# Attentions of a batch planned as six prioritized streams in place of one slot per unit

## The diff under test

Only the plan's order changes; the functions that issue instructions are the same. The slots go. The attentions of a batch become six streams: reads of keys and queries, rows (`neg_rows`), ends of units, joins, first passes and second passes. At each step the plan takes the first stream in that order whose next piece can start by its clock; when the first passes' place is more than LEAD = 2.0 units ahead of the second passes' place, second ones are asked before first ones. The read of unit u waits for the second pass of unit u-3 (three buffers of queries), and for the last units for the end of the second pass whose keys it overwrites; keys and queries of a unit are fetched together. Stores now have a time at which a read may follow, readiness can be a function asked at each step, and the constants by which the scan is woven in are 683 and 300 instead of 677 and 306. The diff is cut to its core.

```diff
-SCAN_LENGTH, ATTENTION_LENGTH, MIXTURE_LENGTH, SHARE = 235.0, 677.0, 306.0, 0.6
-HOP, EARLY, FETCHED, PACE = 0.15, 0.3, 4.0, 1.0
+SCAN_LENGTH, ATTENTION_LENGTH, MIXTURE_LENGTH, SHARE = 235.0, 683.0, 300.0, 0.6
+HOP, EARLY, FETCHED, STORED, LEAD, NEVER = 0.15, 0.3, 4.0, 3.2, 2.0, 1e9
@@ -85,17 +85,22 @@
-        now = clock.at["pe"]
-        able = [k for k in live if ready[k] <= now + EARLY]
-        n = min(able, key=lambda k: at[k] / tracks[k][1]) if able else min(live, key=lambda k: ready[k])
-        clock.at["pe"] = max(now, ready[n])
+        now, when = clock.at["pe"], {k: asked(ready[k]) for k in live}
+        able = [k for k in live if when[k] <= now + EARLY]
+        n = min(able, key=lambda k: at[k] / tracks[k][1]) if able else min(live, key=lambda k: when[k])
+        assert when[n] < NEVER
+        clock.at["pe"] = max(now, when[n])
-            yield step[0], min(ready[k] for k in live)
+            yield step[0], lambda: min((asked(ready[k]) for k in live), default=0.0)
+
+
+def asked(ready):
+    return ready() if callable(ready) else ready
...
-    def first_pass(self, b, s, n, fetched=0.0):
-        yield 0, fetched
-        q0 = n // G * QW
+    def groups(self, s, n):
+
+        for t in range(QT):
+            keys = n // G * QW + (t + 1) * P if s == SELF else S
+            per = 4 if keys <= BANK // 2 else 2 if keys <= BANK else 1
+            for j0 in range(0, HG, per):
+                yield t, j0, per, keys
+
+    def first_pass(self, b, s, n):
         behind = None
 
         def max_of(at):
             self.add("max", *at)
             return self.evict("dve", 0.2 + at[5] * at[6] / 1000, *at)
-        for t in range(QT):
-            keys = q0 + (t + 1) * P if s == SELF else S
-            per = 4 if keys <= BANK // 2 else 2 if keys <= BANK else 1
-            for j0 in range(0, HG, per):
...
+        for t, j0, per, keys in self.groups(s, n):
+            at = ("first", b, s, n, t, j0, per, keys)
+            self.add(*at)
+            self.fill(per * (keys / 2400 + 0.06 * (s == SELF)), *at)
+            self.firsts.setdefault((b, s, n), []).append(at)
+            if behind is not None:
+                max_of(behind)
+            behind = at
+            yield per * keys / 500, self.room()
         max_of(behind)
-        self.rows_ready[b, s, n] = self.work("dve", 1.4, "neg", b, s, n)
-        yield 1, self.room()
 
     def max_rows(self, b, s, n):
-        yield 0, self.rows_ready[b, s, n]
         for j0 in range(0, HG, 2):
             self.rows_ready[b, s, n] = self.through("act", "neg_rows", b, s, n, j0)
-        yield 1, self.room()
...
     def second_pass(self, b, s, n):
-        yield 0, self.rows_ready[b, s, n]
...
-        self.late = ("store", b, s, which, h, KD - 1)
+        self.late = ("store", b, s, which, h, KD - 1), done + STORED
 
     def store_late(self):
         if self.late is not None:
-            self.add(*self.late)
+            item, self.stored[self.late[0][1:5]] = self.late
+            self.add(*item)
             self.late = None
...
-    def ahead(self, s, n):
-
-        return n % G > 1 and (s == CROSS or n < G)
-
-    def slot(self, b, u, other=None, amount=0.0):
...
+
+
+    def after_done(self, b, *needs):
+
+        return lambda: 0.0 if all(self.done[b, of] >= n for of, n in needs) else NEVER
+
+    def reads(self, b):
+
+        units_free = {2 * UNITS - 4: 10, 2 * UNITS - 3: 12, 2 * UNITS - 2: 13, 2 * UNITS - 1: 14}
+        for u, (s, n) in enumerate(self.units):
+            free = max(u - 2, units_free.get(u, 0), UNITS if s == SELF and 2 <= n < G else 0)
+            sources = [(b, s, 1, n // G)] + [(b, s, 0, n // G)] * (s == SELF)
+            yield 0.0, lambda: 0.0 if (self.done[b, "second"] >= free
+                                       and all(key in self.stored for key in sources)) else NEVER
+            stored = max(self.stored[key] for key in sources)
+            if s == SELF:
...
+            self.add("fetch_q", b, s, n)
+            self.fetched[b, u] = max(self.clock.at["pe"], stored) + FETCHED
+
+    def first_stream(self, b):
+        for u, (s, n) in enumerate(self.units):
+            yield 0.0, lambda: self.fetched.get((b, u), NEVER)
+            steps = sum(1 for _ in self.groups(s, n))
+            for i, step in enumerate(self.first_pass(b, s, n)):
+                self.place["first"] = u + (i + 1) / (steps + 1)
+                yield step
+            yield 0.0, self.after_done(b, ("rows", u - 1))
+            self.rows_ready[b, s, n] = self.work("dve", 1.4, "neg", b, s, n)
+            self.place["first"] = u + 1
+            self.done[b, "first"] = u + 1
+            yield 1, self.room()
+
+    def row_stream(self, b):
+        for u, (s, n) in enumerate(self.units):
+            yield 0.0, lambda: max(self.rows_ready.get((b, s, n), NEVER), self.room())
+            self.max_rows(b, s, n)
+            self.done[b, "rows"] = u + 1
+            yield 1, 0.0
+
+    def second_stream(self, b):
+        for u, (s, n) in enumerate(self.units):
+            need = self.after_done(b, ("rows", u + 1), ("end", u - 1))
+            yield 0.0, lambda: max(need(), self.rows_ready.get((b, s, n), 0.0), self.room())
+            steps = sum(1 for k0, _ in BLOCKS[s] if s == CROSS or k0 < n // G * QW + QW)
+            for i, step in enumerate(self.second_pass(b, s, n)):
+                self.place["second"] = u + (i + 1) / (steps + 1)
+                yield step
+            self.place["second"] = u + 1
+            self.done[b, "second"] = u + 1
+            yield 0, self.room()
+
+    def end_stream(self, b):
+        for u, (s, n) in enumerate(self.units):
+            yield 0.0, lambda: self.pv_ready.get((b, s, n), NEVER)
+            yield from self.finish(b, s, n)
+            self.done[b, "end"] = u + 1
+
+    def join_stream(self, b):
+        yield 0.0, lambda: 0.0 if all(("m_out", b, q) in self.uses for q in range(NQ // 2, NQ)) else NEVER
+        yield from self.join_cross(b, 1)
+        yield from self.split_cross(b, 1)
+        for h in range(2):
+            yield 0.0, self.after_done(b, ("end", G * (h + 1)))
+            yield from self.join_self(b, h)
+        yield 0.0, self.after_done(b, ("end", UNITS + G))
+        yield from self.join_mixture(b, 0)
+        yield from self.pieces(b, 0, 0, PIECES // 2)
+
+    def attentions(self, b):
+
+
+        self.units = [(s, n) for s in (CROSS, SELF) for n in range(UNITS)]
+        self.place = {"first": 0.0, "second": 0.0}
+        self.done.update({(b, of): 0 for of in ("first", "rows", "second", "end")})
         if 1 < b + 1 < B:
             self.add("x_load", b + 1)
-        yield from self.first_pass(b, CROSS, 0, self.clock.at["pe"] + FETCHED)
-        yield from self.max_rows(b, CROSS, 0)
+        streams = {"read": self.reads(b), "rows": self.row_stream(b), "end": self.end_stream(b),
+                   "join": self.join_stream(b), "first": self.first_stream(b), "second": self.second_stream(b)}
+        ready = {of: 0.0 for of in streams}
+        while streams:
+            now, when = self.clock.at["pe"], {of: asked(ready[of]) for of in streams}
+            order = [of for of in streams if of not in ("first", "second")]
+            passes = [of for of in ("first", "second") if of in streams]
+            if self.place["first"] > self.place["second"] + LEAD:
+                passes.reverse()
+            able = [of for of in order + passes if when[of] <= now + EARLY]
+            of = able[0] if able else min(order + passes, key=lambda k: when[k])
+            assert when[of] < NEVER
+            self.clock.at["pe"] = max(now, when[of])
+            step = next(streams[of], None)
+            if step is None:
+                del streams[of]
+            else:
+                ready[of] = step[1]
+                yield step[0], lambda: min((asked(ready[k]) for k in streams), default=0.0)
 
     def pieces(self, b, e, first, last):
         for i in range(first, last):
             self.add("piece", b, e, i)
             yield 3, self.clock.run("pool", 1.7, self.clock.run("act", 0.6))
-
-    def attentions(self, b, first=0):
-        joins = [itertools.chain(self.join_cross(b, 1), self.split_cross(b, 1)),
-                 self.join_self(b, 0), self.join_self(b, 1),
-                 itertools.chain(self.join_mixture(b, 0), self.pieces(b, 0, 0, PIECES // 2))]
-        portions = {0: (0, 8.0), 1: (0, 8.0), 2: (0, None), 4: (1, 5.0), 5: (1, 20.0), 6: (1, None),
-                    8: (2, 5.0), 9: (2, 20.0), 10: (2, None), 12: (3, 8.0), 13: (3, 8.0), 14: (3, 10.0), 15: (3, None)}
-        for u in range(first, 2 * UNITS):
-            n, amount = portions.get(u, (0, 0.0))
-            yield from self.slot(b, u, joins[n], 20.0 if amount is None else amount)
-            if amount is None:
-                yield from joins[n]
...
     def end_of_attentions(self, b):
         self.left = iter(())
```

(36 more changed lines are left out.)

## What the kernel has to compute

```python
x = x + ssm(_layernorm(x))         # rmsnorm, in_proj, gated scan over T (16 states), out_proj
x = x + cross(_layernorm(x), ctx)  # 16 heads of depth 16, 154 keys
x = x + block(_layernorm(x))       # _block_fwd

def cross(q, k):                   # _L0_xattn_ref, in short
    logits = jnp.einsum('bhqd,bhkd->bhqk', qh, kh) * scale
    weights = jax.nn.softmax(logits, axis=-1)
    attn = jnp.einsum('bhqk,bhkd->bhqd', weights, vh)
    return attn @ Wo + bo

def _block_fwd(x, ...):            # in short
    h = _ln(x, ln1_g, ln1_b)
    scores = jnp.where(causal, jnp.einsum('bhqd,bhkd->bhqk', q, k) / hd ** 0.5, -jnp.inf)
    a = jnp.einsum('bhqk,bhkd->bhqd', jax.nn.softmax(scores, axis=-1), v) @ Wo + bo + x
    h2 = _ln(a, ln2_g, ln2_b)
    mid = jax.nn.gelu(jnp.einsum('bsd,edf->bsef', h2, e_w1) + e_b1, approximate=False)
    eo = jnp.einsum('bsef,efd->bsed', mid, e_w2) + e_b2
    return jnp.einsum('bse,bsed->bsd', w, eo) + a     # w: softmax of the top 2 of 8 logits
```

## Baseline

| | before |
|---|---|
| timed executions, median (lowest to highest) | 3903.82 us (3898.26 to 3908.14) |
| profiled execution, its own time | 3903.03 us |
| its span in the trace | 3901.7 us |
| TensorE matmul busy | 3433.5 us, 88% |
| VectorE busy | 2115.2 us, 54% |
| ScalarE busy | 1329.5 us, 34% |
| GpSimd busy | 739.7 us, 19% |
| granted TensorE clock, mean | 0.917 of full speed |

### One profiled run, no edit

How to read it: one execution, slowest core, us unless ns; L and a number is a source line. 1 busy time by engine, 2 the same in 40 slices (tenths; PEclk the granted TensorE clock), 3 DMA queues, 4 the chain that set the end, 5 groups by cost and what they waited for, 6 DMA issues and landing times.

```text
span 3901.7 us, 48840 instructions
## 1 busy us (share of the span) xinstructions
PE 3433.5 (88%) x19713; PEld 2422.0 (62%) x19713; DVE 2115.2 (54%) x3890; ACT 1329.5 (34%) x1854; POOL 739.7 (19%) x601
## 2 busy tenths in 40 slices
PE   4678988899997888889999788889999888789998
PEld 3555554478875455458887455547887644447887
DVE  4565456556654455755765446655566544444554
ACT  1123333433322333343332333343332243343332
POOL 0021210022222021012233120102222211002331
PEclk9788899999998799989999889999999888889999
DMA  2011110011112111101112211101111211101111
GB/s 64 0 38 39 45 37 25 28 48 50 54 54 66 34 49 45 29 17 60 55 47 63 62 38 35 49 20 39 55 52 45 71 51 49 49 20 52 62 60 44
DMA packets 126083, 175.79 MB, mean 45 GB/s; under 512 B 19908, under 2 KB 88662, under 8 KB 125846
## 3 DMA queue, kind: packets, MB, share of 16 engines
q1 hardware_dynamic: 125858, 172.67, 15.2%
HBM read 148.47 MB, written 24.15 MB: 44 GB/s over the span
## 4 chain that ended last, share of the span: by engine, by line
PE 73%; DVE 12%; ACT 3%; issue 3%; DMA 1%; POOL 1%; SPq 1%; DVEq 0%; ACTq 0%; POOLq 0%
PE PS L1234 18%; PE PS L1248 17%; PE PS L892 7%; DVE mx L1738 6%; PE PS L1154 5%; PE PS L1133 5%; PE PS L1101 3%; PE PS L1182 3%; PE PS L1170 2%; PE PS L1162 2%; PE PS L1012 1%; PE PS L974 1%; PE PS L998 1%; PE PS L1116 1%; ACT qs L1356 1%
## 5 line engine op out<-in xcount | busy, mean ns | idle before, releaser
L1248 PE MATMUL PS<-mid,w 128*128 128x512 f32 x3072 | 779.0, 390 | 0.0
L1399 ACT ACTIVATE mid_in<-PS,eb 128x512 f32<-128x512 f32 x512 | 353.5, 691 | 968.4 <-PE PS L1234 968.3
L1248 PEld LDWEIGHTS PS<-mid,w 128*128 128x128 f32 x3072 | 577.6, 188 | 120.8
L1368 ACT ACTIVATE pt<-PS 128x1024 f32<-128x1024 f32 (+4 forms) x512 | 422.6, 863 | 524.2 <-PE PS L1136 266.3
L1881 DVE CAST mid<-mid_in 128x512 fp32r<-128x512 f32 x512 | 229.3, 448 | 557.7 <-ACT mid_in L1399 557.1
L1738 DVE TENSOR_REDUCE mx<-PS 128x4 f32<-128x616 f32 (+5 forms) x480 | 445.5, 959 | 132.5 <-PE PS L1105 86.6
L1133 PE MATMUL PS<-qs,keys 99*128 99x512 bf16 (+4 forms) x1024 | 302.1, 384 | 139.1 <-DVE mx L1738 80.7
L1883 DVE TENSOR_TENSOR mid<-mid_in,mid 128x512 fp32r<-128x512 f32 x512 | 383.2, 748 | 17.6
L1101 PE MATMUL PS<-keys,qs 96*128 96x154 bf16 (+4 forms) x1280 | 267.3, 323 | 86.7 <-DVE mx L1738 37.7
L1999 POOL TENSOR_TENSOR w<-w_in,w 128x512 fp32r<-128x512 f32 x128 | 212.3, 1660 | 535.0 <-ACT w L1391 535.0
L1133 PEld LDWEIGHTS PS<-qs,keys 99*128 99x128 bf16 (+1 forms) x1024 | 100.7, 111 | 271.5 <-DVE mx L1738 124.1
(11 more groups left out here) (243 smaller groups left out, 5138.8 us busy)
## 6 DMA issues: line engine op xcount, KB each, us to landing
w_in<-in_L_ffn_e_w SPq DMA_DIRECT2D x128, 256.0 KB, 2.8
w1a_in<-in_L_ffn_e_w SPq DMA_DIRECT2D x64, 256.0 KB, 2.7
w1b_in<-in_L_ffn_e_w SPq DMA_DIRECT2D x64, 256.0 KB, 3.4
keys<-k_store SPq DMA_DIRECT2D x48, 192.0 KB, 3.3
raw<-w_store SPq DMA_DIRECT2D x32, 256.0 KB, 3.4
oT<-w_store SPq DMA_DIRECT2D x32, 256.0 KB, 3.5
xq_store<-parts SPq DMA_DIRECT2D x16, 384.0 KB, 2.8
qs<-xq_store SPq DMA_DIRECT2D x32, 192.0 KB, 3.4
```

Of the source, the lines that this page charges most:

```text
L1248: m = nc.tensor.matmul(pair(use)[:, k * BANK:(k + 1) * BANK], w2[:, f, a, k * P:(k + 1) * P], mid[:, n % (LAG + 1), bb, :], start=(f == 0 ...
L1368: nc.scalar.activation(pt[0:ksz, index % 4, :, a:QW], pair(use).rearrange("p (j k) -> p j k", j=2)[0:ksz, :, a:QW], ACT.Exp, scale=SCALE). ...
L1399: nc.scalar.activation(mid_in[:, n % (LAG + 1), BANK:], PS[:, 6 + n % 2, :], ACT.Gelu, bias=eb1[:, e, f:f + 1]).then_inc(gelu_made, 1)
```

## Expected

The prediction took the attentions to be bound by short handovers TensorE waits for, no single engine being full. It summed 3904 - 58 + 24 = 3870 us, range 3805 to 3930 us.

## Timing with the edit

| | before | after |
|---|---|---|
| timed executions, median (lowest to highest) | 3905.98 us (3898.26 to 3915.99) | 3939.99 us (3933.81 to 3947.64) |
| profiled execution, its span | 3901.7 us | 3932.5 us |
| TensorE matmul busy | 3433.5 us | 3463.7 us |
| TensorE not busy (span less busy) | 468.2 us | 468.8 us |
| granted TensorE clock, mean | 0.917 | 0.910 |

A forecast was written before the change was run, and what follows sets the result against it.

The forecast's parts named there:

- handover and read waits: TensorE's attention waits: 57.7 us around rows, 9.0 us for queries, 20.1 us issue before first passes; some 87 us.
- what bounds the stretch: In the four attention stretches (2070 us) no engine is full, TensorE busy 84%; it waits for short handovers.
- The first term: Attentions: rows ready before their second pass in twelve of sixteen units; two thirds of 87 us back, 58 us.
- The second term: First passes' waits for maxima, PSUM pairs held by VectorE, should grow by a fifth, 24 us.
- The way to the other side: First passes crowd second ones out of three PSUM pairs; maxima waits grow 88 us, 3934 us; slower given 0.30.

The follow-up runs named there:

- both edits: Kernel after with the late units' lead cut to 1.0 and the stream of joins moved to last place: 3889.82 us, ratio 0.9960 to the kernel before.
- control: Kernel after with only the scan's two constants put back (677 and 306 for 683 and 300): 3929.82 us, ratio 1.0071 to the kernel before.

## Review

### Why the prediction was wrong

Forecast was 3870 us, from handover and read waits of 87 us of which two thirds would come back (58 us), less 24 us for more waiting on maxima. Measured were 3940 us, 34 more than before.

- **Right: what bounds the stretch.** The attentions wait for short handovers, and rows made ahead do remove some. Where nothing shares the engines the change wins: batch 3, without a scan, went from 796 to 766 us, and with the scan taken out of all attentions the new order took 3876.4 us against 3953.7 for the old one (one execution each).
- **The first term, 58 us from handovers and reads, was mis-sized.** The waits around the rows (negation, last maximum, copied rows) fell from 57.7 to 42.5 us, 15 us and not 38. The waits for queries and the issue before first passes did not fall at all: they rose from 29.1 to 67.2 us. The prediction named a cause itself (queries fetched only after an older second pass) and yet booked two thirds of these waits as gain. Some 10 us of the rise are at the heads of batches 1 and 2, where they take the place of 15 us of waits for maxima.
- **The second term, 24 us more waiting for maxima, had the wrong sign.** These waits of TensorE fell from 118.4 to 69.3 us. In sum TensorE was idle 468.8 us after 468.2: the forecast of 34 us less idle time failed by the reads and by more waiting in the scan and in the ends of units.
- **The clock was missing from the sum, and it is the whole loss.** TensorE is busy 30.2 us longer for the same matmuls, with a granted clock of 0.910 for 0.917 over the span; in the four batches it is busy at the half clock for 533 us against 461 before. The Trainium skill (TensorE: Matmul & The Clock Gate, Terms) puts the penalty of throttling at the throttled time times one less the granted share. The trace agrees: the half clock was granted for 706 us of the span against 651 before, and half of the difference is 28 us, beside the 30.2 us more of busy time.
- **The way to the other side was named, but not its price.** The prediction's rival was that first passes, always preferred, crowd second ones out, at 3934 us. That the measured 3940 us lie so near is luck: the rival's price was put on waits for maxima, which fell. The crowding itself is there, in the last four units of each batch: the buffers of their keys come free so late that their first passes never get more than two units ahead, so they always win. A second pass whose rows were ready stood still for 15 us, with ScalarE idle for 14.36 us, and then ran alone. The cost is in stretches where VectorE and then ScalarE alone sets the pace and TensorE gets a lower clock (0.72 in one of 16 us with VectorE busy 90%).

The main cause, as far as it is shown: the order in which the last four units of a batch are listed makes TensorE work at a lower clock. In batches 1 and 2, beside the scan, these units went from 150 and 149 us to 189 each, of which in batch 1 about 12 us are work that moved in, 19 a lower clock and 9 idle time; that outweighs the 30 us won in batch 3. With the lead cut to one unit in these four units alone, the whole loss was gone: 3903.3 us; in batch 3, where the same matmuls run in them, TensorE's busy time there fell by 10.5 us as its clock rose from 0.82 to 0.88. How the loss divides stays open. With only the two constants of the scan put back the kernel took 3929.8 us, 26.5 us more than with the cut; but 20 of the 31 us between these two profiled executions lie in batch 0, where the scan does stand elsewhere, and in batch 1 the last four units take 179 us in both. Free of the scan, the crowding costs 8 to 12 us a batch (152 to 156 us for 141 to 145). The joins (norms, projections, stores) are listed above both passes; last in order they gave 15 us against the same run with the constants put back (3915.0 us), with the same doubt over batch 0, and both edits together 40 us (3889.8 us, 0.9960 of the kernel before, interval 0.9939 to 0.9981). About 10 us may belong to the two constants of the scan; the intervals overlap. With both edits batches 1 and 2 beside the scan still took 13 and 22 us more than in the kernel before, in one profiled execution, most of it by a lower clock in the units ahead of the last four; what lowers it there is open.

### What to carry to other kernels

A priority between two kinds of work that load different engines must bind where the buffers bind: here a lead limit of 2.0 never applied to units whose lead could reach two units and not pass it, and the preferred kind ran as a block. Keep such pieces in step, and look in the trace for stretches in which one helper engine is at 90% and the other near zero. Compare busy time times granted clock, not idle time alone: an order can leave TensorE's idle time unchanged and still cost 1% through its clock. And check a control batch by batch: this one held its second variable fixed in two of four batches, and most of the difference lay in a third.

### What the runs showed of the hardware

The granted clock also falls where TensorE is hardly idle. In the kernel before it was busy 5.83 of 6 us, over half of them with the 8-column matmuls of the gate's logits, and the next 7 us ran at 0.54:

```profile
1612.00:1618.00 6.00, 5.83 (x40) 3.91 (x39) 1.92 (x3) 1.94 (x2) 0.00 (x0) 0.97 0.01 3
1618.00:1625.00 7.00, 7.00 (x26) 2.16 (x27) 4.97 (x15) 2.06 (x3) 0.00 (x0) 0.54 0.00 0
```

And it can stay low through a busy stretch. In the kernel after, 36 us with TensorE busy 76% were followed by 24 us at half speed, although it was busy 94% of those:

```profile
1543.00:1579.00 36.00, 27.42 (x195) 14.26 (x194) 20.39 (x36) 10.78 (x14) 1.01 (x1) 0.91 0.13 33
1579.00:1603.00 24.00, 22.55 (x94) 11.86 (x93) 10.15 (x28) 5.98 (x10) 0.00 (x0) 0.50 0.01 1
```
